# First neighbour mask converted behind the second norm group, first expert weights issued in the tile loops, expert weights in quarters

### Which function is being tuned?

```python
def reference(x, adj, ...):
    # layer 0: masked attention over the graph, then gated experts (hidden 512)
    x = x + _L0_gnn_ref(_layernorm(x), adj, weight, bias, node_w, edge_w)
    x = x + _L0_ffn_ref(_layernorm(x)[None], Wg, bg, W1, W3, W2)[0]
    # layer 1: sum over neighbours, then experts (hidden 1024)
    x = x + _L1_gnn_ref(_layernorm(x), adj, W, b)
    x = x + _L1_ffn_ref(_layernorm(x)[None], gate_w, w1, b1, w2, b2)[0]
    return x

def _L1_gnn_ref(x, adj, W, b):
    agg = jnp.matmul(adj, x)
    return jax.nn.relu(jnp.matmul(agg, W.T) + b)

def _L1_ffn_ref(x, gate_w, w1, b1, w2, b2):
    topk_vals, topk_idx = jax.lax.top_k(x_flat @ gate_w.T, 2)
    topk_w = jax.nn.softmax(topk_vals, axis=-1)      # comb: these, scattered to (T, E)
    for e in range(E):
        h = jax.nn.gelu(x_flat @ w1[e].T + b1[e], approximate=False)
        out = out + comb[:, e:e + 1] * (h @ w2[e].T + b2[e])
```

### Which lines change?

- Attention: the two loads of expert 0's weights are issued in the step of tile 3, not ahead of tile 0.
- Neighbours: the loads of expert 0's weights and of the biases are issued in the step of tile 3. The first mask is converted after the lower parts of the second group, not after the statistics of the first.
- Experts: the weights of experts 1 to 7 come in 28 quarters, one ahead of each list from the fifth on (tiles 4 to 31). A quarter waits until the quarter before it has landed.

```diff
 # attend, ScalarE
-                act.dma_start(a["FIRST"][:], a["w_in"][0][:, :, 0:2 * H0]).then_inc(first_in, 16)
-                act.dma_start(a["FIRST_OUT"][:], a["w_out"][0][:, :, 0:D]).then_inc(first_in, 16)
...
+                    if known(t) and t == 3:
+                        act.dma_start(a["FIRST"][:], a["w_in"][0][:, :, 0:2 * H0]).then_inc(first_in, 16)
+                        act.dma_start(a["FIRST_OUT"][:], a["w_out"][0][:, :, 0:D]).then_inc(first_in, 16)
                     act.wait_ge(mask_ready, t + 1)
 # Weights
-    def load(self, sp, e):
-
+    QUARTERS = 4
+
+    def load(self, sp, e, q):
+
+        n = (e - 1) * self.QUARTERS + q
+        if n > 0:
+            sp.wait_ge(self.out_loaded, n * 16)
+            sp.wait_ge(self.in_loaded, n * 16)
         m = self.w_in.shape[2] // E
-        if e > 1:
-            sp.wait_ge(self.out_loaded, (e - 1) * 16)
-            sp.wait_ge(self.in_loaded, (e - 1) * 16)
-        sp.dma_start(self.WI[:, :, e * m:(e + 1) * m], self.w_in[:, :, e * m:(e + 1) * m]).then_inc(self.in_loaded, 16)
-        sp.dma_start(self.WO[:, :, e * D:(e + 1) * D], self.w_out[:, :, e * D:(e + 1) * D]).then_inc(self.out_loaded, 16)
+        c = slice(e * m + q * m // self.QUARTERS, e * m + (q + 1) * m // self.QUARTERS)
+        sp.dma_start(self.WI[:, :, c], self.w_in[:, :, c]).then_inc(self.in_loaded, 16)
+        kh = self.w_out.shape[1]
+        k, c = slice(q * kh // self.QUARTERS, (q + 1) * kh // self.QUARTERS), slice(e * D, (e + 1) * D)
+        sp.dma_start(self.WO[:, k, c], self.w_out[:, k, c]).then_inc(self.out_loaded, 16)
 # experts, SyncE
+                quarters = [(e, q) for e in range(1, E) for q in range(w.QUARTERS)]
+                AHEAD = 4
+
                 def load_pairs(t, uses, slot, first, last):
-                    if known(t) and t % 4 == 2 and 0 < t // 4 + 1 < E:
-                        w.load(sp, t // 4 + 1)
+                    if known(t) and AHEAD <= t < AHEAD + len(quarters):
+                        w.load(sp, *quarters[t - AHEAD])
...
-                tiles(sp, S, load_pairs, head=4 * E)
+                tiles(sp, S, load_pairs, head=AHEAD + len(quarters))
 # experts, VectorE (and the same for w.out_loaded)
-                            dve.wait_ge(w.in_loaded, e * 16)
+                            dve.wait_ge(w.in_loaded, e * (w.QUARTERS * 16))
 # neighbours, ScalarE
-                act.dma_start(w.first_in, a["w_in"][1][:, :, 0:H1]).then_inc(first_in, 16)
-                act.dma_start(w.first_out, a["w_out"][1][:, :, 0:D]).then_inc(first_in, 16)
-                w.load_biases(act)
...
                     tail(t - 1, 1 - slot, first)
+                    if known(t) and t == 3:
+                        act.dma_start(w.first_in, a["w_in"][1][:, :, 0:H1]).then_inc(first_in, 16)
+                        act.dma_start(w.first_out, a["w_out"][1][:, :, 0:D]).then_inc(first_in, 16)
+                        w.load_biases(act)
                     if not known(t) or t >= 3:
                         gate.copy_rows(act, t - 3, 1 - slot)
 # neighbours, VectorE
                 statistics(0)
-                adjacency(0, 0, 0)
                 for g in range(G):
                     if g + 1 < G:
                         statistics(g + 1)
                     lower(g)
+                    if g == 1:
+                        adjacency(0, 0, 0)
```

More of the change, by code:

```diff
@@ L922, in load_biases @@
         eng.dma_start(self.BO[:], self.b_out.partition_broadcast(P)).then_inc(self.b_loaded, 16)
-    def load(self, sp, e):
-        m = self.w_in.shape[2] // E
-        if e > 1:
-            sp.wait_ge(self.out_loaded, (e - 1) * 16)
-            sp.wait_ge(self.in_loaded, (e - 1) * 16)
-        sp.dma_start(self.WI[:, :, e * m:(e + 1) * m], self.w_in[:, :, e * m:(e + 1) * m]).then_inc(self.in_loaded, 16)
-        sp.dma_start(self.WO[:, :, e * D:(e + 1) * D], self.w_out[:, :, e * D:(e + 1) * D]).then_inc(self.out_loaded, 16)
+    QUARTERS = 4
[4 more added lines that the diff above has]
+            sp.wait_ge(self.in_loaded, n * 16)
+        m = self.w_in.shape[2] // E
+        c = slice(e * m + q * m // self.QUARTERS, e * m + (q + 1) * m // self.QUARTERS)
[3 more added lines that the diff above has]
+        sp.dma_start(self.WO[:, k, c], self.w_out[:, k, c]).then_inc(self.out_loaded, 16)
     def loaded(self, sp):
-        sp.wait_ge(self.out_loaded, (E - 1) * 16)
-        sp.wait_ge(self.in_loaded, (E - 1) * 16)
+        sp.wait_ge(self.out_loaded, (E - 1) * self.QUARTERS * 16)
+        sp.wait_ge(self.in_loaded, (E - 1) * self.QUARTERS * 16)
 def experts(nc, a, bank, name, w, H, r, acc, pairs):
@@ L1230, in split_w_out @@
                         if c == 0:
-                            dve.wait_ge(w.out_loaded, e * 16)
+                            dve.wait_ge(w.out_loaded, e * (w.QUARTERS * 16))
                         split(*w_out_half(e, c), w_out_hi[c], w_out_ready[c], t + 1, ((second_half, second_done)[c], t))
```

### Where does the old version spend its time?

The page is one execution under the profiler, slowest core; times in us unless marked ns, Lnnn a source line. Parts: engine busy times, 40 slices in busy tenths (PEclk is TensorE's granted clock), DMA queues, the critical chain, the costliest instruction groups (busy, mean ns, idle before and its releaser), DMA issues. The chain is left out here.

```text
span 1790.2 us, 36369 instructions
## 1 busy us (share of the span) xinstructions
PE 1557.0 (87%) x9216; PEld 1295.2 (72%) x9216; DVE 1032.8 (58%) x3475; ACT 621.3 (35%) x1399; POOL 822.7 (46%) x1578
## 2 busy tenths in 40 slices
PE   5899999999999984799999808999738899999994
PEld 5788888888888873688887704555428898888894
DVE  5456666666666654455565435677645556666642
ACT  2323333333333321132222223111115465555562
POOL 0033333333333423567676602777734454445451
PEclk9999999999999996899999958999959999999997
DMA  5043333333333413633233274778437422222223
GB/s 184 11 155 133 133 132 132 132 132 132 136 139 139 132 41 121 183 48 53 47 49 51 46 221 103 155 158 161 86 108 198 102 38 36 37 35 35 35 36 93
DMA packets 186808, 183.38 MB, mean 102 GB/s; under 512 B 116507, under 2 KB 171673, under 8 KB 183241
## 3 DMA queue, kind: packets, MB, share of 16 engines
q1 hardware_dynamic: 153096, 123.95, 24.2%
q0 software_dynamic: 25984, 31.06, 10.4%
q10 hardware_dynamic: 7680, 27.84, 4.0%
HBM read 108.41 MB, written 55.65 MB: 92 GB/s over the span
## 5 line engine op out<-in xcount | busy, mean ns | idle before, releaser
L1074 PE MATMUL bank<-ffn_w_in_parts,ffn_x_t 128*128 128x512 f32 x1416 | 366.9, 408 | 1.7 <-DVE ffn_w_in_parts L1207 1.4
L1074 PEld LDWEIGHTS bank<-ffn_w_in_parts,ffn_x_t 128*128 128x128 f32 x1416 | 265.1, 195 | 56.8 <-DVE ffn_w_in_parts L1207 4.7
L1098 PE MATMUL bank<-ffn_w_out_parts,ffn_hidden_t 128*128 128x256 f32 x2124 | 288.3, 291 | 15.8 <-DVE ffn_hidden_t L1197 15.7
L1098 PEld LDWEIGHTS bank<-ffn_w_out_parts,ffn_hidden_t 128*128 128x128 f32 x2124 | 266.5, 194 | 20.3 <-issue 14.5
L825 PE MATMUL bank<-h_t,attn_h_tile 128*128 128x512 f32 (+1 forms) x1092 | 259.5, 387 | 4.0 <-POOL attn_h_tile L663 4.0
L871 PE MATMUL bank<-support,attn_probs_t 128*128 128x512 f32 x650 | 248.2, 414 | 1.6 <-DVE attn_probs_t L720 1.6
L825 PEld LDWEIGHTS bank<-h_t,attn_h_tile 128*128 128x128 f32 x1092 | 193.7, 189 | 42.3 <-issue 4.2
L1038 POOL DMA_INDIRECT x<-ffn_y,ffn_dst x118 | 198.7, 1684 | 52.1 <-issue 50.0
L701 ACT CAST attn_probs_t<-bank 128x512 fp32r<-128x512 f32 (+1 forms) x182 | 98.6, 556 | 331.6 <-PE bank L840 331.6
L1391 PE MATMUL bank<-normed_parts,nbr_adj_t 128*128 128x512 f16 x676 | 166.3, 390 | 53.5 <-DVE normed_parts L1543 53.5
L720 DVE TENSOR_TENSOR attn_probs_t<-bank,attn_probs_t 128x512 fp32r<-128x512 f32 (+1 forms) x182 | 116.5, 652 | 155.1 <-ACT attn_probs_t L701 155.1
(11 more groups left out here) (270 smaller groups left out, 2332.1 us busy)
## 6 DMA issues: line engine op xcount, KB each, us to landing
adj_tile<-in_adj SPq DMA_DIRECT2D x25, 1663.5 KB, 6.9
mask<-attn_mask ACTq DMA_DIRECT2D x26, 832.0 KB, 3.4
w_w_in<-in_w SPq DMA_DIRECT2D x7, 1024.0 KB, 6.0
w_w_in<-in_w_t SPq DMA_DIRECT2D x7, 1024.0 KB, 6.0
w_w_out<-in_w_t SPq DMA_DIRECT2D x7, 1024.0 KB, 9.4
w_w_out<-in_w SPq DMA_DIRECT2D x7, 512.0 KB, 7.0
x<-attn_x_out SPq DMA_DIRECT2D x26, 128.0 KB, 1.7
xn<-attn_x_normed SPq DMA_DIRECT2D x26, 128.0 KB, 2.1
```

Of the source, the lines that this page charges most:

```text
L1074: ins = pe.matmul(bank[2 + 2 * slot + b][:, :], XT[:, slot, xp, k, :], WIP[:, wp, k, b * CH:(b + 1) * CH], start=n == 0 and k == 0, stop=n ...
L1098: ins = pe.matmul(bank[7][:, 0:D], HTT[:, hp, k, :], WOP[:, wp, k, :], start=n == 0 and k == 0, stop=n == 2 and k == KH - 1)
```

### How fast was the old version?

| what | us |
|---|---|
| median of 3 runs | 1792.74 |
| the profiled execution: its time | 1791.93 |
| the profiled execution: its span | 1790.2 |
| TensorE busy (matmuls) | 1557.0 (87%) |
| VectorE / ScalarE / GpSimd busy | 1032.8 / 621.3 / 822.7 |
| share of the chain that ended last on the lists' transfers | 3.0% |
| neighbours' products (L1391): busy, idle before them for the lower parts | 166.3, 53.5 |
| ScalarE's queue at the start of neighbours, issuing the first weights and biases (L1444, L1445, L921, L922) | 0.65, 0.68, 3.65, 1.67 |
| 1050 to 1075 us: TensorE busy, DMA share, GB/s | 3.14, 0.80, 199 |
| 1330 to 1350 us: TensorE busy, DMA share, GB/s | 18.12, 0.73, 227 |

### Faster or slower?

The kernel now needs 1.6% less time.

The kernel after took 1763.83 us (median of 4 runs, 1762.09 to 1765.26) against 1790.17 us before (median of 4 runs), a ratio of 0.9844 with a 95% interval of 0.9821 to 0.9867. The profiled execution of the kernel after has a span of 1760.3 us, and its mean granted TensorE clock is 0.951, against 0.939 before.

A forecast was written before the change was run, and what follows sets the result against it. The prediction took TensorE (87% busy) to bound the kernel, starving at the starts of the last three large stages. Terms of -12.5 (neighbours), +2 (tile 3) and -11 (experts) gave about -21 us, 1772 us, range 1759 to 1783.

The forecast's parts named there:

- Faster, 1772 us in a range of 1759 to 1783: Whole kernel: about -21 us, to 1772 us; faster by over 0.5% given 0.87, within 0.5% 0.09.
- Experts: 11 us from lists that no longer stand behind a whole expert: Experts stages: lists go ahead of weights or wait for a quarter only, giving back 6 us in layer 0, 5 in layer 1.
- Neighbours, start: 7.5 us, and 5 us from later waits: Start of neighbours: two groups' work fills VectorE's mask wait; products start near 1061.5, saving 7.5 us, plus about 5 later.
- Neighbours, tile 3: a cost of 2 us, for ScalarE's issuing: Neighbours, tile 3: ScalarE issues the moved loads for some 6.7 us ahead of copies TensorE needs; charged 2 us.
- The freed transfers make the mask's arrival safe: Start of neighbours: 3 MB of first weights and biases leave the first mask's way, making its arrival safe; no separate size.
- Attention's first weights: zero: Attention: moving the loads of the first weights was counted as zero.
- The other side: a quarter costs nearly what a whole expert does, and lists come slower than tiles use them: Experts, layer 0: at say 7 us per quarter, TensorE starves 1.3 us on 28 lists, +36 us, about 1808; slower 0.04.
- the estimate of 4.3 us: Experts: a quarter of 0.5 MB takes about 4.3 us by the slope of two landing times, below the tile's 6.5 us.

### Why was the prediction right in sum and wrong in its largest term?

The main cause of the measured gain is the size of the weight transfers in the two experts stages. With only the quarters put into the kernel before it took 1771.3 us against 1793.2, -21.9 us (ratio 0.9868); the whole change gave -26.3 us (ratio 0.9844). They help because GpSimd's gathers (the rows of a tile's nodes, which TensorE waits for) and scatters (its results) run beside the weights: while whole experts of 2 MB (layer 1) were loaded, a gather took 6.8 us to land (median) and a scatter 5.7, where with only the quarters changed they took 3.7 and 4.6, and with no weights under way 2.8 and 3.9.

- **Faster, 1772 us in a range of 1759 to 1783.** Measured 1763.8. The direction and the range held; the sum was 21 us, the result 26.
- **Experts: 11 us from lists that no longer stand behind a whole expert.** A list is the 1 KB of node numbers that a tile's gather needs; it comes on the same queue as the weights. This step failed in its mechanism and in its size. The rows that it rests on name the gather as what TensorE waited for, and not the list. With four quarters in a row, lists again behind a whole expert and longer, GpSimd waited 11.6 us for one list where the longest such wait had been 5.2, and the kernel still gained 20.6 us. With whole experts and the first four lists let through first it gained nothing (ratio 1.0005). What starved TensorE were not late lists but slow gathers and scatters. In the trace before GpSimd waited only 0.9 us for lists, and 18.6 for scatters, in the stretch where TensorE waited 7.2 us for gathers; those rows could have told it beforehand.
- **The size of that term.** It counted TensorE's waits for gathers behind the first product (9.9 and 7.3 us) and took 11 of these 17.2. They fell to 2.1 and 1.2, which is 13.9 us; the two stages together became 23.9 us shorter. The rest was not in the sum. The first wait for a gather, counted as one that nothing could shorten, became 2.0 and 3.0 us shorter. And the products themselves became shorter: TensorE's busy time fell by 8.4 us over the kernel, 6.8 of them in these two stages, and by 8.3 with only the quarters changed. Some waits of TensorE were followed by a stretch at the lower clock. The kernel before, layer 1, by the timeline:

```profile
1362.04 0.44 PE L1063 MATMUL bank<-ffn_identity,ffn_x_gathered 128*128 128x128 f32 x2 [2.55 <-DMA ffn_x_gathered<-xn,ffn_tok]
1362.24 3.13 PE L1098 MATMUL bank<-ffn_w_out_parts,ffn_hidden_t 128*128 128x256 f32 x24
...
1377.67 0.44 PE L1063 MATMUL bank<-ffn_identity,ffn_x_gathered 128*128 128x128 f32 x2 [1.96 <-DMA ffn_x_gathered<-xn,ffn_tok]
1377.87 4.63 PE L1098 MATMUL bank<-ffn_w_out_parts,ffn_hidden_t 128*128 128x256 f32 x24
```

The wait of 1.96 us is followed by 24 products that take 4.63 us and not 3.13, another 1.5 us. The wait of 2.55 us is not: its 24 products take 3.13 us. So the clock does not fall behind each wait, and these rows do not say which. Nor is a lower busy time a gain by itself: with whole experts that start two lists later it fell by 5.3 us, and the kernel was no faster. In the first 100 us of the two stages the granted clock was 0.87 and 0.86 before and 0.93 and 0.93 after, a mix of stretches at 1.2 GHz and at 2.4. The windows of the kernel before, layer 1 and then layer 0 (TensorE busy and its matmuls in the first places behind the length, granted clock, share and GB/s of the transfers at the end):

```profile
1314.90:1414.90 100.00, 79.36 (x486) 70.93 (x487) 51.68 (x105) 44.66 (x125) 41.55 (x70) 0.87 0.63 177
687.30:787.30 100.00, 76.86 (x416) 65.46 (x416) 46.17 (x105) 23.47 (x44) 53.24 (x87) 0.86 0.56 148
```

The same windows of the kernel after:

```profile
1296.00:1396.00 100.00, 85.33 (x541) 75.45 (x542) 59.17 (x120) 50.81 (x144) 46.55 (x77) 0.93 0.57 151
686.00:786.00 100.00, 85.95 (x490) 71.35 (x491) 54.91 (x129) 27.59 (x52) 62.06 (x103) 0.93 0.57 138
```

541 matmuls instead of 486 fit into the 100 us of layer 1, and 490 instead of 416 into those of layer 0.

- **Neighbours, start: 7.5 us, and 5 us from later waits.** Right in the rows: the first product came 27.9 us into the stage and not 34.9, and the later waits for a group's parts fell from 8.9 to 4.7 us. With the first mask converted in its old place the gain beyond that of the quarters was gone (ratio 0.9877; 0.9868 with only the quarters), though the intervals are too wide to show it by the times alone. In the two profiles the stage became only 4.3 us shorter, where the prediction had 10.5 with its 2 us of cost, because the step of tile 3 took back more than that. Left as it was, this stage took 280.8 to 293.7 us in the profiles; with the new order on VectorE as the only change in it, it took 273.1.
- **Neighbours, tile 3: a cost of 2 us, for ScalarE's issuing.** Mis-sized, and for the wrong reason. ScalarE issued the four loads in 2.9 us. The cost was in the transfers: the 3 MB of weights and biases held back a mask's transposing load (14.95 us in the queue, not 3.5), and TensorE stood 5.4 us and then took 3.17 us for products of 1.67. With these loads back at the stage's start the same mask held the queue for 3.77 us, the 5.4 us wait was gone, and the kernel took 1757.8 us, 6.0 us less; the two ratios' intervals (0.9766 to 0.9833, and 0.9821 to 0.9867) overlap a little.
- **The freed transfers make the mask's arrival safe.** Not needed. With the loads at the start and the late conversion, the mask was converted 28.0 us into the stage without a wait. The late conversion hides the mask by itself. The freed transfers alone, with the mask converted in its old place, brought the first product to 25.5 us into the stage and no gain, as the last group then came at 43.4 us and not at 38.9.
- **Attention's first weights: zero.** The stage measured 601.4 and 599.8 us, which does not speak against it. It was not tried alone.
- **The other side: a quarter costs nearly what a whole expert does, and lists come slower than tiles use them.** It did not happen. The first quarters of layer 1 went through every 3.8 to 4.5 us, each with a list; the estimate of 4.3 us, from the two landing times, was good.

The Trainium skill, page "DMA: Bandwidth & Descriptors", section "Issuing engines are not separate DMA queues", says that transfers started by ScalarE, SyncE or GpSimd run on the same 16 DMA engines and interleave. The trace agrees: gathers from GpSimd took 6.8 us beside loads from SyncE and 2.8 alone. The same page of the Trainium skill, section "Queues, rings and completion order", says that each DMA engine goes round its queues packet by packet. By that rule a gather would not stand behind all that SyncE has queued, yet long rows would give SyncE a longer turn. The runs agree in part: short rows with a whole expert under way gained 9.7 us, but a quarter under way with long rows gained 16.1, so the amount matters beyond the length of a turn.

What stays open is why the amount under way slows a gather: no run here looked inside the DMA engines.

### What carries over to other kernels?

Where bulk loads run beside small transfers that the critical path waits for, cut the loads into pieces and let each wait for the one before; here quarters of 0.375 and 0.5 MB gave 22 us, and it made no difference with which list they began. Before a wait for a gather is put down to its index list, look at how long the gather itself takes to land with and without the bulk load beside it. A load moved out of a crowded start lands on what runs later: charge it by the transfers it meets, here the load of a mask, and not by the time to issue it.

### What did the runs show of the hardware?

- A gather of 128 KB landed in 2.8 us with no weights under way, in 6.8 us (median) beside whole experts of 2 MB, in 4.3 us beside a whole expert in 1 KB rows, and in 3.7 us beside quarters of 0.5 MB. Row length and amount under way both count.
- A quarter of the same size, cut by partitions (32 of 128) and not by columns, was followed by the next after 5.1 us on average at the start of layer 1, and not after 4.1; a list went with each.
- A transposing load of 0.8 MB held its queue for 14.95 us with 3 MB of plain loads beside it, and for 3.77 us at the same place with those loads issued earlier.
- An idle time of 1.96 us was followed by a run of products at partly half clock, one of 2.55 us was not. Over the kernel the mean granted clock rose with the change from 0.939 to 0.951, and the same matmuls took 8.4 us less busy time, over a quarter of the difference between the two profiled spans. With whole experts that start two lists later the clock rose to 0.943 and the busy time fell by 5.3 us without a gain. The Trainium skill, page "TensorE: Matmul & The Clock Gate", Part 1, says that the array's default is the lower clock and that activity releases it; the trace agrees, with 3.17 us for seven products right behind the idle time of 5.40 us and 1.67 us for seven in full flow.
